# Expert gate and up products as three fp32r products each, weighed after the product on GpSimd

## The edit

- The gate and up weights are loaded raw and split on the chip in 8 chunks of 704 columns (`split`): ScalarE rounds a chunk to fp32r (high), GpSimd subtracts (low). The raw and low parts lie where layer 0's queries and keys were, or beside them; the load waits until layer 0 is done with them.
- The transposed tokens ahead of the experts are split likewise: ScalarE makes the high part, VectorE the low one.
- Each gate and up product becomes three fp32r products: high by high, high by low, low by high. An up product is no longer cut by experts.
- `scale` goes. After VectorE's product, GpSimd multiplies the tile in place by its experts' combine rows (`weigh`), in one operation for each expert in the tile; the last tile's is VectorE's. `down` waits for it. 14 slots of products in place of 20.
- The keys of a stack are made per batch, in four operations in place of two.
- The orders of all engines are new.

```diff
-H_SLOTS, X_SLOTS, ROW_SLOTS = 20, 3, 4
+H_SLOTS, ROW_SLOTS = 14, 4
+CHUNKS = 4
+CHUNK = ET * 128 // CHUNKS
...
     # GpSimd
-                if step[0] == "scale":
-                    m = step[1]
-                    b = m // E
...
-                    pool.wait_ge(comb_in[m % ROW_SLOTS], 16 * (m // ROW_SLOTS + 1))
-                    if m >= X_SLOTS:
-                        wait_product(pool, last_tile_of(m - X_SLOTS))
-                    nc.gpsimd.tensor_tensor(xs[:, m % X_SLOTS, :], xt[:, b, :], comb_row[:, m % ROW_SLOTS, :],
-                                            ALU.mult).then_inc(scaled, 1)
+                if step[0] == "split":
+                    n = step[1]
+                    w, cols = n % 2, slice(n // 2 * CHUNK, (n // 2 + 1) * CHUNK)
+                    pool.wait_ge(split_hi, n + 1)
+                    nc.gpsimd.tensor_tensor(w_lo[w][:, cols], w_raw[w][:, cols],
+                                            w_hi[w][:, cols].bitcast(F32), ALU.subtract).then_inc(split_lo, 1)
+                if step[0] == "weigh" and step[1] < TILES - 1:
+                    n = step[1]
+                    b, t = n // ET, n % ET
+                    wait_product(pool, n)
+                    if n:
+                        pool.wait_ge(weighed, n)
+                    for e, first, end in experts_of(t):
+                        if first:
+                            link(ins)
+                        m = b * E + e
+                        pool.wait_ge(comb_in[m % ROW_SLOTS], 16 * (m // ROW_SLOTS + 1))
+                        h = e_h[first:end, n % H_SLOTS, :]
+                        ins = nc.gpsimd.tensor_tensor(h, h, comb_row[first:end, m % ROW_SLOTS, :], ALU.mult)
+                    ins.then_inc(weighed, 1)
...
     # ScalarE
+                elif kind == "split":
+                    n = step[1]
+                    w, cols = n % 2, slice(n // 2 * CHUNK, (n // 2 + 1) * CHUNK)
+                    act.wait_ge(ld_experts[w], 16)
+                    nc.scalar.copy(w_hi[w][:, cols], w_raw[w][:, cols]).then_inc(split_hi, 1)
...
     # VectorE
+                elif kind == "turn" and step[1] == 3:
...
+                    nc.vector.tensor_tensor(qk_lo[:, b, tokens].bitcast(F32R), tr[:, 0:HT], qk_hi[:, b, tokens],
+                                            ALU.subtract).then_inc(tr_read, 1)
...
+                    if n == TILES - 1:
...
+                        nc.vector.tensor_tensor(e_h[:, n % H_SLOTS, :], e_h[:, n % H_SLOTS, :],
+                                                comb_row[:, m % ROW_SLOTS, :], ALU.mult).then_inc(last_weighed, 1)
...
     # TensorE, step up
-                    mm(gate_bank, e_w[0][:, t * 128:(t + 1) * 128], xt[:, b, :]).then_inc(gate_full, 1)
+                    cols = slice(t * 128, (t + 1) * 128)
+                    x_hi, x_lo = qk_hi[:, b, :].bitcast(F32R), qk_lo[:, b, :].bitcast(F32R)
+                    mm(gate_bank, w_hi[0][:, cols], x_hi, stop=False)
+                    mm(gate_bank, w_hi[0][:, cols], x_lo, start=False, stop=False)
+                    mm(gate_bank, w_lo[0][:, cols], x_hi, start=False).then_inc(gate_full, 1)
...
-                    pe.wait_ge(scaled, b * E + max(part[0] for part in experts_of(t)) + 1)
-                    for e, first, end in column_tiles(t):
-                        last = mm(up_bank[first:end, :], e_w[1][:, t * 128 + first:t * 128 + end],
-                                  xs[:, (b * E + e) % X_SLOTS, :])
-                    last.then_inc(up_full, 1)
+                    mm(up_bank, w_hi[1][:, cols], x_hi, stop=False)
+                    mm(up_bank, w_hi[1][:, cols], x_lo, start=False, stop=False)
+                    mm(up_bank, w_lo[1][:, cols], x_hi, start=False).then_inc(up_full, 1)
     # TensorE, step down
-                    wait_product(pe, n)
+                    if n < TILES - 1:
+                        pe.wait_ge(weighed, n + 1)
+                    else:
+                        pe.wait_ge(last_weighed, 1)
```

More of the change, by code:

```diff
@@ L59 @@
[L59 to L83, removed]
@@ L94 @@
[L94 to L102, removed]
+        scale_q keys.0 norm.0.0.0 normed.0.0.0 norm.0.0.1 norm.0.1.0 turn.0.0.0 normed.0.0.1 query.0.0.0
+        turn.0.0.1 query.0.0.1 turn.0.1.0 norm.0.1.1 normed.0.1.0 stack.0.0 query.0.1.0 normed.0.1.1 v_ones
@@ new lines @@
+        ctx_r turn.0.1.1 stack.0.1 stack.0.2 scan.0.0 scan.0.1 scan.0.2 scan.0.3 scan.0.4 scan.0.5 query.0.1.1
+        scan.0.6 scan.0.7 keys.1 scan.1.0 scan.1.1 shift.0 scan.1.2 stack.0.3 scan.1.3 scan.1.4 exps.0.0
+        scan.1.5 values_in.0 exps.0.1 exps.0.2 scan.1.6 scan.1.7 exps.0.3 scan.2.0 exps.0.4 scan.2.1 rests.0
+        scan.2.2 shift.1 values.0 exps.1.0 gates scan.2.3 bias.0.0 exps.1.1 scan.2.4 scan.2.5 exps.1.2 share.0
+        bias.0.1 scan.2.6 rests.1 scan.2.7 exps.1.3 exps.1.4 scan.3.0 values_in.1 scan.3.1 scan.3.2 shift.2
@@ new lines @@
+        values.1 scan.3.3 exps.2.0 scan.3.4 exps.2.1 scan.3.5 scan.3.6 exps.2.2 scan.3.7 exps.2.3 stack.1.0
+        scan.4.0 share.1 exps.2.4 scan.4.1 scan.4.2 rests.2 shift.3 values.2 stack.1.1 exps.3.0 scan.4.3
+        exps.3.1 scan.4.4 share.2 scan.4.5 exps.3.2 scan.4.6 scan.4.7 scan.5.0 exps.3.3 exps.3.4 rests.3
+        scan.5.1 stack.1.2 shift.4 scan.5.2 values.3 exps.4.0 scan.5.3 ffn_w exps.4.1 scan.5.4 scan.5.5 exps.4.2
+        stack.1.3 scan.5.6 share.3 scan.5.7 exps.4.3 scan.6.0 exps.4.4 rests.4 join.0.0.0 scan.6.1 values.4
@@ new lines @@
+        shift.5 mlp_up.0.0 scan.6.2 join.0.0.1 exps.5.0 exps.5.1 scan.6.3 scan.6.4 mlp_down.0.0 mlp_up.0.1
+        exps.5.2 scan.6.5 share.4 normed.1.0.0 norm.1.0.0 normed.1.0.1 exps.5.3 scan.6.6 mlp_down.0.1 scan.6.7
+        scan.7.0 exps.5.4 norm.1.0.1 turn.1.0.0 rests.5 ffn_up.0.0.0 scan.7.1 shift.6 ffn_up.0.0.1 scan.7.2
+        turn.1.0.1 values.5 scan.7.3 ffn_up.0.1.0 ffn_up.0.0.2 scan.7.4 exps.6.0 scan.7.5 exps.6.1 ffn_up.0.1.1
+        ffn_down.0.0 norm.2.0.0 scan.7.6 ffn_up.0.1.2 exps.6.2 scan.7.7 exps.6.3 share.5 normed.2.0.0 exps.6.4
@@ new lines @@
+        ffn_down.0.1 rests.6 turn.2.0.0 values.6 norm.2.0.1 shift.7 query.1.0.0 normed.2.0.1 turn.2.0.1 exps.7.0
+        exps.7.1 query.1.0.1 bias.2.0 exps.7.2 share.6 exps.7.3 exps.7.4 rests.7 values.7 share.7 scan.8.0
+        scan.8.1 join.0.1.0 scan.8.2 scan.8.3 mlp_up.1.0 scan.8.4 scan.8.5 join.0.1.1 scan.8.6 mlp_down.1.0
+        scan.8.7 mlp_up.1.1 norm.1.1.0 scan.9.0 scan.9.1 mlp_down.1.1 shift.8 scan.9.2 scan.9.3 turn.1.1.0
+        exps.8.0 scan.9.4 ffn_up.1.0.0 ffn_up.1.0.1 normed.1.1.0 turn.1.1.1 normed.1.1.1 exps.8.1 scan.9.5
@@ new lines @@
+        norm.1.1.1 exps.8.2 ffn_up.1.1.0 ffn_up.1.0.2 exps.8.3 exps.8.4 clamp.8.0 clamp.8.1 scan.9.6 load.0
+        load.1 scan.9.7 ffn_up.1.1.1 ffn_down.1.0 rests.8 ffn_up.1.1.2 scan.10.0 shift.9 scan.10.1 clamp.8.2
+        norm.2.1.0 values.8 ffn_down.1.1 scan.10.2 normed.2.1.0 load.2 exps.9.0 norm.2.1.1 exps.9.1 exps.9.2
+        scan.10.3 turn.2.1.0 scan.10.4 scan.10.5 scan.10.6 query.1.1.0 turn.2.1.1 exps.9.3 clamp.9.0 scan.10.7
+        clamp.9.1 exps.9.4 share.8 query.1.1.1 clamp.9.2 scan.11.0 normed.2.1.1 rests.9 scan.11.1 values.9
@@ new lines @@
+        shift.10 scan.11.2 scan.11.3 exps.10.0 split.0 scan.11.4 split.1 scan.11.5 bias.2.1 exps.10.1 clamp.10.0
+        scan.11.6 exps.10.2 scan.11.7 exps.10.3 clamp.10.1 exps.10.4 share.9 split.2 rests.10 scan.12.0 shift.11
+        scan.12.1 values.10 scan.12.2 scan.12.3 exps.11.0 exps.11.1 scan.12.4 clamp.10.2 clamp.11.0 scan.12.5
+        exps.11.2 clamp.11.1 exps.11.3 scan.12.6 scan.12.7 split.3 clamp.11.2 split.4 exps.11.4 share.10
+        rests.11 scan.13.0 scan.13.1 values.11 shift.12 scan.13.2 scan.13.3 exps.12.0 exps.12.1 scan.13.4
@@ new lines @@
+        scan.13.5 share.11 exps.12.2 clamp.12.0 scan.13.6 split.5 exps.12.3 clamp.12.1 scan.13.7 exps.12.4
+        rests.12 join.1.0.0 scan.14.0 clamp.12.2 scan.14.1 shift.13 out_proj.0.0 scan.14.2 norm.3.0.0 join.1.0.1
+        exps.13.0 out_proj.0.1 split.6 scan.14.3 scan.14.4 values.12 normed.3.0.0 exps.13.1 norm.3.0.1 scan.14.5
+        turn.3.0.0 clamp.13.0 normed.3.0.1 scan.14.6 split.7 exps.13.2 exps.13.3 turn.3.0.1 scan.14.7 clamp.13.1
+        clamp.13.2 exps.13.4 share.12 route.0 rests.13 scan.15.0 scan.15.1 shift.14 values.13 comb.0 scan.15.2
@@ new lines @@
+        exps.14.0 scan.15.3 exps.14.1 scan.15.4 scan.15.5 share.13 exps.14.2 scan.15.6 clamp.14.0 scan.15.7
+        exps.14.3 exps.14.4 rests.14 up.0 shift.15 values.14 clamp.14.1 exps.15.0 clamp.14.2 weigh.0 exps.15.1
+        up.1 exps.15.2 exps.15.3 weigh.1 clamp.15.0 clamp.15.1 weigh.2 share.14 exps.15.4 weigh.3 up.2 rests.15
+        values.15 up.3 up.4 share.15 clamp.15.2 up.5 join.1.1.0 join.1.1.1 out_proj.1.0 normed.3.1.0 weigh.4
+        weigh.5 norm.3.1.0 norm.3.1.1 up.6 down.0 out_proj.1.1 normed.3.1.1 weigh.6 up.7 turn.3.1.0 down.1
@@ new lines @@
+        down.2 turn.3.1.1 weigh.7 down.3 route.1 up.8 down.4 down.5 down.6 down.7 weigh.8 comb.1 weigh.9 up.9
```

(140 more changed lines are left out.)

77 lines of the change are left out of this document (21 added, 56 removed).

## What the kernel has to compute

```python
logits = xt @ Ws + bs
topk_w, topk_idx = jax.lax.top_k(logits, 2)
topk_w = softmax(topk_w)
combine = sum(one_hot(topk_idx, 8) * topk_w[..., None], axis=1)   # token x expert
g = einsum('td,edf->tef', xt, Wg)      # d = 128, f = 344
u = einsum('td,edf->tef', xt, Wu)
h = silu(g) * u
y = einsum('tef,efd->ted', h, Wd)
out = einsum('ted,te->td', y, combine)
```

## Where the time went without the edit

| | before |
|---|---|
| median of 3 runs | 311.43 us (307.92 to 315.92) |
| the profiled execution, its own time | 312.97 us |
| its span in the profile | 310.8 us |
| TensorE matmul busy | 277.3 us, 89% |
| VectorE busy | 207.5 us, 67% |
| ScalarE busy | 111.3 us, 36% |
| GpSimd busy | 62.1 us, 20% |
| TensorE share of the chain that ended last | 74% |
| mean granted TensorE clock | 0.982 |

### Profiler output for the unedited kernel

The page is one execution under the profiler, slowest core; times in us unless marked ns, Lnnn a source line. Parts: engine busy times, 40 slices in busy tenths (PEclk is TensorE's granted clock), DMA queues, the critical chain, the costliest instruction groups (busy, mean ns, idle before and its releaser), DMA issues.

```text
span 310.8 us, 4003 instructions
## 1 busy us (share of the span) xinstructions
PE 277.3 (89%) x1324; PEld 163.3 (53%) x1324; DVE 207.5 (67%) x548; ACT 111.3 (36%) x217; POOL 62.1 (20%) x68
## 2 busy tenths in 40 slices
...
GB/s 134 80 103 177 107 2 0 1 2 1 2 52 347 260 2 29 73 2 1 0 5 177 61 0 29 7 70 34 61 9 38 32 34 0 2 0 35 0 2 34
DMA packets 10568, 15.57 MB, mean 50 GB/s; under 512 B 2210, under 2 KB 7716, under 8 KB 10164
## 3 DMA queue, kind: packets, MB, share of 16 engines
...
## 4 chain that ended last, share of the span: by engine, by line
PE 74%; DVE 14%; ACT 4%; issue 3%; DMA 1%; POOL 1%; ACTq 1%; DVEq 0%; POOLq 0%
PE ps L861 68%; DVE mx L743 4%; PE ps L924 2%; PE ps L967 2%; DVE k_st L397 2%; DVE ex L763 2%; ACT ex L566 1%; DMA bq<-in_bq 1%; PE ps L892 1%; DVE xn L727 1%; POOL rstd L482 1%; ACT q_st L559 1%; PE ps L977 1%; DVE mx_parts L756 1%; DVE stats L715 1%
## 5 line engine op out<-in xcount | busy, mean ns | idle before, releaser
L743 DVE TENSOR_REDUCE mx<-ps 128x2 f32<-128x308 f32 x128 | 57.1, 472 | 12.9 <-PE ps L861 11.0
L861 PE MATMUL ps<-xs,e_up 128*128 128x512 f32 (+2 forms) x128 | 53.4, 602 | 0.0
L861 PE MATMUL ps<-k_st,q_st 128*128 128x308 f32 x128 | 48.5, 409 | 4.9 <-DVE mx L743 4.6
L566 ACT ACTIVATE ex<-ps 128x512 f32<-128x512 f32 x80 | 45.2, 599 | 15.1 <-PE ps L861 13.6
L861 PE MATMUL ps<-xt,e_gate 128*128 128x512 f32 x88 | 46.2, 607 | 0.4 <-DVE xn L837 0.3
L861 PEld LDWEIGHTS ps<-e_down,e_h 128*128 128x128 f32 x352 | 41.8, 192 | 7.9 <-issue 6.6
L861 PE MATMUL ps<-e_down,e_h 128*128 128x128 f32 x352 | 42.5, 276 | 0.0
L861 PEld LDWEIGHTS ps<-k_st,q_st 128*128 128x128 f32 x128 | 25.4, 200 | 24.8 <-DVE mx L743 17.0
L517 POOL TENSOR_TENSOR xs<-xt,q_st 128x512 f32<-128x512 f32 x16 | 20.4, 1282 | 88.5 <-DVE e_h L850 73.6
L861 PE MATMUL ps<-q_st,k_st 128*128 128x512 f32 x80 | 34.5, 456 | 2.5 <-ACT ex L566 1.3
L837 DVE SCALAR_TENSOR_TENSOR o_tok<-o_tok,ps 128x512 f32<-128x512 f32 x22 | 15.1, 686 | 30.9 <-ACT o_tok L627 30.9
(11 more groups left out here) (100 smaller groups left out, 322.7 us busy)
## 6 DMA issues: line engine op xcount, KB each, us to landing
...
e_down<-in_experts SPq DMA_DIRECT2D x1, 1408.0 KB, 11.6
...
```

Source lines behind the costliest of these rows:

```text
L566: nc.scalar.activation(ex[:, u % 2, t, :], ps[:, E_BANK[n % 2], :], ACT.Exp).then_inc(e_read, 1)
L743: nc.vector.tensor_reduce(mx[:, u % 2, k // 2, 2 * (k % 2):2 * (k % 2) + 2], ps[:, A_BANK[n % 2], 0:2 * S].rearrange("p (h s) -> p h s", h=2),
L861: return nc.tensor.matmul(o, lhsT, rhs, start=start, stop=stop, skip_group_check=True)
```

## Measured

New time over old: 0.9484, so faster.

The changed kernel takes 293.66 us (median of 4 runs, 291.63 to 294.65) beside 310.08 us for the kernel before (307.92 to 315.92). The ratio is 0.9484, with a 95% interval of 0.9389 to 0.9579: 16.4 us faster. The prediction, 285 us with a range of 274 to 297, has the direction and holds the time, but the gain forecast was 26 us, from 311.4 us.

What follows compares the result with a forecast made beforehand. TensorE was taken to bound the experts' stretch to the end. From 311.4 us, 26 us came off there and 2 us earlier, with 2 us added at the end: near 285 us, range 274 to 297.

Steps and rivals of the forecast that it cites:

- TensorE bounds the experts' stretch: From 203.7 us to the end, 103.9 us of unbroken TensorE while other engines wait; changes to its work there reach the end.
- Three fp32r products cost 3 x 0.23 us against 0.86 us: Gate and up products: 264 fp32r products at 0.23 us, 61 us, replace 108 float32 products at 0.86 us, 93 us.
- The rival: Gate and up: fp32r products in a row don't overlap, 0.39 us each, 103 us; about 323 us; chance of slower 0.04.
- 20 extra float32 products at 0.86 us: Up products of tiles holding two experts: extra column tiles make 64 ups beside 44 gates, each priced at 0.86 us.
- GpSimd's 70 us fit under TensorE's stretch: Experts: GpSimd's multiplying, about 70 us, some 60 us of it in a TensorE stretch of 78 us, fits closely.
- the longer wait of each down product: Experts: each down product waits for one step more, adding 2 us at the end.
- splitting under it costs 0 to 2 us: Under attention: splitting the weights, some 14 us of GpSimd and 6 us of ScalarE, has room and costs 0 to 2 us.
- 2 us come out of the early products: Gate and up products ahead of the TensorE-bound stretch, where attention still waits on VectorE: 2 us saved.

## Afterwards

### Why the prediction was right in direction and 9 us too low

The kernel got faster because TensorE, which bounds the last 100 us alone, has less to do there, and from two sources of nearly equal size. Weighing the product instead of the tokens lets an up product of a tile that holds two experts be made in one piece: the kernel before with that one thing changed took 300.25 us instead of 311.07 (four runs, from 296.12 to 303.78), and its last unbroken stretch of TensorE 94.94 us instead of 103.93. Three fp32r products instead of one float32 product give the rest: the changed kernel with float32 products put back took 303.61 us instead of 293.66, and the stretch 92.26 us instead of 81.17. The 2.7 us between 94.94 and 92.26 are three down products that the new orders make before the stretch begins, 36 instead of 39 left in it. So 9.0 + 2.7 + 11.1 = 22.8 us of it are accounted for.

Point by point:

- *TensorE bounds the experts' stretch, and its work there reaches the end.* Right. After the change it is again one piece of TensorE, 81.17 us of the 292.0 us span.
- *Three fp32r products cost 3 x 0.23 us against 0.86 us for a float32 one.* Right, mechanism and size: the forecast gave 88 x 0.86 - 264 x 0.23 = 15 us for the kernel and, as 177 of the 216 gate and up records lay behind 200 us, 12 us there; 11.1 us were measured in the unbroken stretch. The rival, that they would not overlap and take 0.39 us each, did not happen.
- *The column tiles of cut tiles cost 20 extra float32 products at 0.86 us.* This term was mis-sized. The price of a whole product was put on pieces of 64 and 32 columns, which partly overlap: two pieces of 64 took 1.01 us together. It made 17 us in all; 15 of the 20 pieces lie in the unbroken stretch, 12.9 us at that price, and with the up products left uncut in the kernel before the stretch was 9.0 us shorter, so the price was 3.9 us too high there. The Trainium skill, page "TensorE: Matmul & The Clock Gate", section "Why this matters for your kernels", says that narrow products into distinct column groups run concurrently. The trace agrees for two pieces of 64 columns and only in part for 64, 32 and 32, which took 1.98 us.
- *GpSimd's 70 us fit under TensorE's stretch, and the longer wait of each down product costs 2 us at the end.* The fit is right: GpSimd was busy for 71.0 us with 55 pieces, and with no weighing at all TensorE's last stretch was 81.16 us instead of 81.17. The 2 us at the end were not there.
- *Attention: splitting under it costs 0 to 2 us, and 2 us come out of the early products.* The step that was missing lies here. GpSimd's weighing runs while VectorE norms the last 256 tokens, the two operations take 2.52 us instead of 0.59, and TensorE, which waits for those tokens, is busy for half of 194 to 198 us. From 198 to 202 us its granted clock is 0.50, the lower of its two levels. With the weighing held until the norming is done, the kernel took 289.34 us instead of 293.66, the clock there was 1.00, and the 46 matmul records that follow took 6.13 instead of 9.33 us. That is 4.3 us given back by holding GpSimd's work for a few operations. The last stretch then began 0.9 us earlier than in the kernel before, with three more down products, 2.7 us, already made, so the 2 us from the early products did come out. The forecast asked only whether GpSimd had the time, not whom it would slow.

The kernel before already showed a smaller case. There one GpSimd multiplication met the same norming, and the two operations of VectorE took 1.53 us:

```profile
193.83 1.53 DVE L727 TENSOR_SCALAR xn<-x,mv,rstd 128x128 f32<-128x128 f32 x2 [0.65 <-POOL rstd L482]
...
193.77 1.27 POOL L517 TENSOR_TENSOR xs<-xt,q_st 128x512 f32<-128x512 f32 x1
```

The splitting, too, meets VectorE's work. In the changed kernel two short operations of the chain, with medians of 0.18 us, take 1.54 and 1.19 us beside GpSimd's split and the addition behind it, and TensorE idles for 2.41 us behind them:

```profile
138.75 1.54 DVE L801 CAST mx_parts<-mx 128x16 fp32r<-128x16 f32 x1
140.32 1.19 DVE L802 TENSOR_TENSOR mx_parts<-mx,mx_parts 128x16 fp32r<-128x16 f32 x1
...
138.56 1.69 POOL L528 TENSOR_TENSOR w_lo<-w_raw,w_hi 128x704 fp32r<-128x704 f32 x1 [2.56 <-ACT w_hi L651]
140.22 2.48 POOL L511 TENSOR_TENSOR x<-x,bias_out 128x512 f32<-128x512 f32 x2
```

No run moved that work, so what it costs the kernel, forecast at 0 to 2 us, stays open.

The two misses, 3.9 us of the cut and 4.3 us of the collision, make up some 8 of the 9 us between the time forecast and the time measured. Smaller ones, 1 us less from fp32r and the 2 us at the end that did not come, go in opposite directions.

On the collision, the Trainium skill, page "SBUF — State Buffer", section "Who interferes with whom", says that GpSimd shares one pair of ports with VectorE, that whoever issues first has the pair for its whole instruction while the other is blocked, and that `tensor_scalar` operations, as this norming is, can be among those that contend. The traces agree with it: these VectorE operations alone took 0.59 us for two, beside GpSimd's they took about as long as GpSimd's own 1.3 us each. VectorE's two operations for each tile, which read one operand from PSUM, kept their 687 ns beside GpSimd. That the ports are the cause isn't shown here. That the coincidence is, the run with the weighing held shows.

That the clock fell because TensorE was starved is argued from the order of events, and the run with the weighing held is consistent with it. It isn't a fixed price: with the float32 products put back the norming was slow too (2.21 us for two), TensorE was busy for 2.77 of 4 us, and the clock there stayed at 1.00. The places move as well: with the weighing held, and with float32 put back, the clock fell to 0.50 near 160 us, where it did not fall in the changed kernel's trace. So 3.2 us for the 46 records is what one trace shows, and how much of the 4.3 us is the clock's in every launch is open.
